# A conditioned four-layer block on eight cores: load queues, warm-up and the order of a few steps changed

### What is the reference?

```python
# x: (64, 64, 256), cond: (64, 64); everything float32
# layer 0: conditioned norm, gated FFN, quantised down projection
scale = cond @ norm_w.T + 1.0
h = x * (scale[:, None, :] * rsqrt(mean(x * x) + 1e-6))
val, gate = split(h @ up_w.T, 2)
h = val * gelu(gate)
x = act_quant(h) @ weight_quant(down_w).T + x
# layer 1: adaptive norm, 16-head attention, then swiglu FFN (1024 wide)
x = x + a_alpha * attention(gamma * rmsnorm(x) + beta)
x = x + f_alpha * swiglu(gamma2 * rmsnorm(x) + beta2)
# layer 2: layernorm plus tanh(cond @ lin_w.T + lin_b)
# layer 3: adapter, whose weights are made from the condition
Wd_b = Wd + ((cond @ Wdd.T + bdd) * 0.1).reshape(B, 128, 256)
Wu_b = Wu + ((cond @ Wdu.T + bdu) * 0.1).reshape(B, 256, 128)
x = x + relu(x @ Wd_b + bd) @ Wu_b + bu
```

### Which lines change?

The small conditioning load moves to the head of SyncE's list, and both halves of the first up quarter go to ScalarE's queue. The 14 warm-up products become 7 before and 5 after the `ct0` product. The scaling of the fourth tile comes one quarter sooner on VectorE, the third tile's split comes ahead of the second reciprocal root on GpSimd, and ScalarE's list is changed to suit. The second adapter piece is loaded ahead of the attention weights. The fourth adapter product (`hyper(3)`) and its copy out come ahead of the keys and of the third tile's quantised copy.

```diff
-WARM_UP = 14
+WARM_UP = (7, 5)
 ...
+                sp.dma_start(condw_in[:, 0:NB + D], cond_w[:, 0:NB + D]).then_inc(cond_in_ld, 16)
                 load_x_t(0)
-                sp.dma_start(up_in(0, 0), w_up[0][:, 0:512]).then_inc(up_first_ld, 16)
-                sp.dma_start(up_in(0, 1), w_up[0][:, 512:1024]).then_inc(up_ld[0], 16)
                 load_x(0)
 ...
                 load_hyper(0)
+                load_hyper(1)
                 sp.dma_start(wb[:, :, :, :].rearrange("p a c d -> p (a c d)"), w_attn).then_inc(wb_ld, 16)
-                load_hyper(1)
                 load_hyper(2)
 ...
                 split_up(3)
+                split_a(2)
                 rsqrt_a(1)
-                split_a(2)
                 split_a(3)
 ...
             def _(act):
-                act.dma_start(condw_in[:, 0:NB + D], cond_w[:, 0:NB + D]).then_inc(cond_in_ld, 16)
+                act.dma_start(up_in(0, 0), w_up[0][:, 0:512]).then_inc(up_first_ld, 16)
+                act.dma_start(up_in(0, 1), w_up[0][:, 512:1024]).then_inc(up_ld[0], 16)
 ...
                 gelu_of(1, 1)
+                a_high(2)
                 gelu_of(0, 2)
-                a_high(2)
-                gelu_of(1, 2)
                 a_high(3)
                 act.wait_ge(x_ld[1], 16)
                 squares(2, sq_first)
+                gelu_of(1, 2)
+                squares(3, sq_first)
                 gelu_of(0, 3)
-                squares(3, sq_first)
 ...
+                hyper_out(3)
                 quants(2)
                 quants_out(2)
                 quants(3)
                 queries_out(0)
-                hyper_out(3)
                 values_out(0)
 ...
                     if q == 1:
                         a_scale(2)
-                    if q == 2:
                         a_scale(3)
 ...
             def _(pe):
+                def warm_up(part):
+                    for _ in range(WARM_UP[part]):
+                        pe.matmul(bank_h[:, :], quant[:, 0, 0:P], quant[:, 0, 0:512], start=True, stop=True)
+
 ...
-                for _ in range(WARM_UP):
-                    pe.matmul(bank_h[:, :], quant[:, 0, 0:P], quant[:, 0, 0:512], start=True, stop=True)
+                warm_up(0)
                 pe.wait_ge(cond_in_ld, 16)
                 for c in range(DC):
                     ins = pe.matmul(ct0_ps[:, c], ...)
                 ins.then_inc(ct0_done, 1)
+                warm_up(1)
 ...
                 hyper(2)
+                hyper(3)
 
                 keys(0)
                 quants_turn(2)
                 queries(0)
-                hyper(3)
                 a_down(2)
```

### What did one profiled run look like?

The page is one execution under the profiler, slowest core; times in us unless marked ns, Lnnn a source line. Parts: engine busy times, 40 slices in busy tenths (PEclk is TensorE's granted clock), DMA queues, the critical chain, the costliest instruction groups (busy, mean ns, idle before and its releaser), DMA issues.

```text
span 158.5 us, 2857 instructions; the slowest of 8 cores (153.8 to 158.5 us)
## 1 busy us (share of the span) xinstructions
PE 135.5 (85%) x1082; PEld 99.0 (62%) x1082; DVE 93.1 (59%) x177; ACT 77.5 (49%) x158; POOL 53.7 (34%) x65
## 2 busy tenths in 40 slices
PE   7859995999969995922999999869999998997862
PEld 2347854757538652412586567447999898996651
DVE  0164696998597328970096676387366488633520
ACT  3095439674554699607335452765434334333341
POOL 3045536400200005944840000203315247998300
PEclk9965999999999999595799999999999999999999
DMA  6799999954959879999679999970429500000012
GB/s 109 216 325 248 241 424 325 306 203 147 294 157 240 296 246 347 238 311 245 203 273 269 351 357 296 312 269 0 72 50 314 167 4 4 0 0 4 0 66 70
DMA packets 10159, 31.69 MB, mean 200 GB/s; under 512 B 1440, under 2 KB 5088, under 8 KB 7456
## 3 DMA queue, kind: packets, MB, share of 16 engines
q1 hardware_dynamic: 10064, 31.42, 65.0%
q10 hardware_dynamic: 80, 0.07, 0.5%
HBM read 28.34 MB, written 2.62 MB: 195 GB/s over the span
## 4 chain that ended last, share of the span: by engine, by line
PE 55%; DVE 15%; DMA 13%; ACT 7%; issue 5%; SPq 2%; POOL 1%; POOLq 0%; DVEq 0%; ACTq 0%
PE bank_h L1094 7%; PE bank_u L75 6%; PE bank_u L77 5%; PE bank_u L76 5%; DMA ring<-w_ffn 5%; DMA ring<-w_up 4%; DMA v_bd<-v_raw 4%; PE bank_u L1114 2%; PE bank_g L1114 2%; PE bank_g L1209 2%; DVE prod L746 2%; DVE prod L771 2%; PE bank_p L77 2%; PE bank_p L75 2%; PE bank_p L76 2%
## 5 line engine op out<-in xcount | busy, mean ns | idle before, releaser
L1094 PE MATMUL bank_h<-ring,small 128*32 128x512 f32 x128 | 18.7, 655 | 2.2 <-ACT hy_out L532 2.0
L404 POOL TENSOR_SCALAR mean_sq<-sumsq 128x2 f32<-128x2 f32 x6 | 1.1, 191 | 54.4 <-ACT xn L489 53.9
L457 POOL TENSOR_TENSOR act_lo<-act_f,act_hi 128x256 fp32r<-128x256 f32 x16 | 11.8, 738 | 21.4 <-ACT act_hi L680 21.4
L450 POOL TENSOR_TENSOR wc_lo<-ring,wc_hi 128x1024 fp32r<-128x1024 f32 x6 | 14.1, 2360 | 5.1 <-ACT wc_hi L540 4.9
L75 PE MATMUL bank_u<-wa_hi,a_hi 128*128 128x512 f32 x22 | 10.4, 474 | 2.7 <-ACT a_hi L500 2.7
L532 ACT ACTIVATE hy_out<-bank_h 128x512 f32<-128x512 f32 x16 | 9.5, 592 | 6.0 <-PE bank_h L1094 6.0
L680 ACT ACTIVATE act_hi<-act_f 128x256 fp32r<-128x256 f32 x16 | 6.7, 418 | 8.9 <-DVE act_f L957 8.9
L616 ACT ACTIVATE prob<-prob 128x512 f32<-128x512 f32 x8 | 5.0, 629 | 12.0 <-DVE prob L889 12.0
L75 PE MATMUL bank_u<-h_hi,wc_hi 128*128 128x256 f32 x32 | 9.3, 292 | 1.3 <-ACT h_hi L544 1.0
L76 PE MATMUL bank_u<-wa_lo,a_hi 128*128 128x512 f32 x22 | 9.6, 438 | 0.0
L77 PE MATMUL bank_u<-wa_hi,a_lo 128*128 128x512 f32 x22 | 9.6, 437 | 0.0
(11 more groups left out here) (194 smaller groups left out, 385.6 us busy)
## 6 DMA issues: line engine op xcount, KB each, us to landing
ring<-w_hyper SPq DMA_DIRECT2D x16, 1024.0 KB, 8.6
ring<-w_ffn SPq DMA_DIRECT2D x3, 1024.0 KB, 8.6
adapter_weights<-hy_out SPq DMA_DIRECT2D x32, 64.0 KB, 4.2
ring<-w_up SPq DMA_DIRECT2D x3, 512.0 KB, 9.3
ring<-w_down SPq DMA_DIRECT2D x1, 1024.0 KB, 13.6
wb<-w_attn SPq DMA_DIRECT2D x1, 1024.0 KB, 17.9
wd<-adapter_weights SPq DMA_DIRECT2D x2, 512.0 KB, 6.8
wu<-adapter_weights SPq DMA_DIRECT2D x2, 512.0 KB, 7.9
```

The source lines that it names most:

```text
L450: pool.tensor_tensor(wc_lo[:, i, cols], slot_of(FFN_PIECE[i])[:, cols], wc_hi[:, i, cols].bitcast(F32), ALU.subtract).then_inc(ffn_lo_made, 1)
L457: pool.tensor_tensor(act_lo[:, m], act_f[:, m % 2], act_hi[:, m].bitcast(F32), ALU.subtract).then_inc(act_lo_made, 1)
L1094: ins = pe.matmul(bank_h[32 * j:32 * (j + 1), :], cond2[:, :], slot_of(HYPER_PIECE[k])[:, j * 512:(j + 1) * 512], start=True, stop=True)
```

### How fast was the old version?

| | before |
|---|---|
| median of 3 runs | 160.16 us |
| the profiled execution's own time | 160.27 us |
| span of the slowest core (core 7) | 158.5 us |
| spans of the other cores | 153.8 to 157.2 us |
| TensorE busy | 135.5 us (85%) |
| VectorE, ScalarE, GpSimd busy | 93.1, 77.5, 53.7 us |
| mean granted clock, core 7 | 0.946 |

### Faster or slower?

Run time went down by 0.68%.

The changed kernel takes 159.69 us against 160.56 us for the kernel before (medians of 20 executions each). The ratio is 0.9932 with a 95% interval of 0.9909 to 0.9954, so about 1.1 us is gained: clear of the noise, under 2%, and less than a third of the 3.5 us that were forecast. Ratios here leave out the executions in which the cores of a die ran longer at a lower granted clock (up to 172.31 us), which the medians include.

A forecast was written before the change was run, and what follows sets the result against it. The prediction took the kernel to be bound by TensorE fed late, then by one TensorE order that also paces the ring. It summed 0.5 + 1 + 0.3 + 0.8 + 0.9 = 3.5 us off 160.2 to 156.7 us, range 153.4 to 159.6.

The forecast's parts named there:

- The third tile's orders: Third tile: taking its split ahead of the root and its scaling earlier shortens the chain through VectorE, 0.3 us.
- The new head: Start of the kernel: the up quarter landing sooner and the split warm-up together, 1.5 us in the sum.
- The first up quarter lands sooner: Start of the kernel: issued from ScalarE's queue about 0.45 us sooner, the quarter lands about that much sooner, 0.5 us.
- its way to end slower: Up halves delay the turned x, first product 1 us later at low clock, adapter product holds keys: 162 us; chance 0.04.
- The split warm-up keeps the clock up: First up products: idle cut to about 1 us, full clock about one third of the way through, 1 us back.
- The adapter product fits into the wait for the normalised tile: Ahead of the keys: about 1.06 us of work fills TensorE's 1.5 us wait, keys about 0.3 us later; 0.8 us gained.
- Shorter backlog ahead of the values: Values' transfer, awaited 5.9 us by TensorE: first FFN load issued 4 to 5 us sooner shortens its backlog, 0.9 us.
- It stays to the end: Later stages: they are TensorE's own work, so the summed 3.5 us stays to the end, 156.7 us.
- later terms: Behind the head: third tile's orders 0.3 us, adapter product 0.8 us, shorter backlog 0.9 us.

### Why was the prediction wrong: 3.5 us forecast, 1.1 us measured?

The time fell 0.7% (ratio 0.9932, interval 0.9909 to 0.9954). The main cause is in two places. The third tile's orders (its split sooner on GpSimd, a scaling sooner on VectorE, ScalarE's list to suit) take TensorE's wait for that tile's split and a collision of VectorE with GpSimd off the path to the keys: with these orders put back the kernel took 1.0031 of the time before (0.999 to 1.0072). And the fourth adapter product, moved ahead of the keys, lets the scores come sooner and lets the first FFN load start about 5 us sooner, so that the values land sooner: the kernel before with this order alone took 0.9955 (0.992 to 0.9989), and the changed kernel with the FFN load, and the stores behind it, held at their old place 0.9984 (0.9945 to 1.0024). The new head, on which the prediction counted for 1.5 us, brings nothing: with the old head put back it was 0.9949 (0.9907 to 0.9992).

- **The first up quarter lands sooner: 0.5 us. This step failed.** The quarter did land sooner, much more than forecast: its copy started at 3.6 to 4.4 us on all cores, against 5.2 to 8.0 us. But I took the limit from the chain of the slowest core, where the quarter was late (8.0 us). On the other seven cores of the kernel before, the quarter was not what the start waited for: on all eight, VectorE's first scaling began 0.04 us after the conditioning was ready, which the 14 warm-up products set. The change made the conditioning ready at 6.1 instead of 7.2 us (medians), and then x was late: it was issued at 1.36 us instead of 0.72 us, behind the conditioning and beside both up halves, took 6.0 us to land instead of 3.3 us, and the scaling waited 0.76 to 2.07 us for it. The first product moved from 9.02 to 9.27 us (median of the cores). With x issued first the conditioning was the late one, and the scaling began at 8.7 us. The Trainium skill, "DMA: Bandwidth & Descriptors", section "Issuing engines are not separate DMA queues", says that transfers from different engines run on the same 16 transfer engines and interleave. By that rule, what the quarter gains, its neighbours lose, and the traces agree. The late x is what the prediction named as its way to end slower. It came, at a price of 0.25 us in the median core here, and of 1.1 and 1.2 us in two more kernels with this head (10.1 and 10.2 us against 9.02 us).
- **The split warm-up keeps the clock up: 1 us. This step failed too.** It shortened the idle ahead of the first product from 2.7 to 1.5 us on the slowest cores. But on seven of the eight cores the five products behind the wait still came at 0.40 to 0.43 us, at 1.2 GHz, and on the eighth they came at 0.22 us and a wait of 2.9 us followed: every core ran 8 to 13 up products at 0.43 us. Before, the unbroken 14 reached the full clock on six cores, three cores kept it through the gap, and 0 to 8 products were slow on all but one core. The split therefore gives slow products where there had been fewer. With the warm-up whole and everything else as changed the kernel took 0.9976 (0.9942 to 1.0009), so undoing the split alone wins nothing either.
- **The third tile's orders: 0.3 us. Right in sign, too small.** The earlier split that I counted is real: it ends TensorE's wait of 0.9 to 1.6 us ahead of that tile's first product. I had not seen that the orders also let GpSimd finish filling `v_bd` (1.8 us) before VectorE rounds the first tile. That rounding had taken 1.85 to 2.51 us on the eight cores and takes 0.75 us now. I had read the 2.51 us in the chain and not asked why the same work of another tile took 0.73 us further down in it. The two go together. The rounding began 16.6 us behind the first up product before and 16.3 us with the orders and the old head. Still long, it would have held the first turning of a quantised copy about where it was; with the rounding short but the split late, only the wait of at most 0.26 us that stood directly ahead of that turning would have gone (an estimate from TensorE's waits). A new wait of 1.33 us for the down weights' absolute sums takes much of it back, and 0.6 to 0.7 us is left to the keys. How much of that reaches the end differs. With the new head, putting the orders back cost 0.99% (1.0031 against 0.9932, from different sets of executions), about 1.6 us with more than half a us of doubt either way. With the old head, having them, and the second adapter piece earlier, on top of the adapter product gave 0.9949 against 0.9955.
- **The adapter product fits into the wait for the normalised tile: 0.8 us off all that follows. Right up to the scores.** With this order alone the keys came 0.35 us later (0.3 forecast), and the first scores come 8.25 instead of 9.3 us behind them, so 0.7 us is left. But all that follows has to pass TensorE's wait for the values (4.2 to 6.4 us on the cores of the kernel before). With the FFN load held the scores still came 0.7 us sooner by this count, and the first product with the values did not (62.8 us after the first up product, 62.6 us before).
- **Shorter backlog ahead of the values: 0.9 us. Right in sign, too large beside the term above.** The keys to the first product with the values took 25.9 us before and 24.4 us after, and 25.8 us with the FFN load held. But 1.05 us of these 1.5 us is the adapter product itself, no longer between the keys and the issue of the values' transfer (17.3 us before, 16.3 us after). From that issue to the first use the median core went from 8.3 to 7.8 us. The two terms stood in the sum with 1.7 us. The order that they describe, tried alone, was worth 0.7 us of the time (0.2 to 1.3).
- **It stays to the end. This failed in part.** From the first product with the values to the end it took 84.9 us against 84.4 us, with the granted clock back at full 1 us later behind the wait.

So of the later terms, 2.0 us in the sum, the third tile's came out above its size ahead of the keys and the adapter's two together below it, and the head, 1.5 us in the sum, came out at nothing or worse. How much worse stays open. The kernel with the adapter order alone took 0.9955 and the third tile's orders are worth about 1% with the new head; if both simply added, the whole would be near 0.986, so the head and the load order would cost the rest, up to 1.2 us. But putting the old head back gave 0.9949, no gain over 0.9932, with intervals that overlap, so they do not simply add. The traces side with a cost: three profiles with the new head as it stands have the first product at 9.3, 10.1 and 10.2 us, three with the old one at 9.0, 9.1 and 9.1 us. The earlier load of the second adapter piece was not tried by itself. Nor was the fill of `v_bd` moved alone, so that it is the collision, and not another part of the same reordering, that lengthens the rounding rests on the rounding's rows on all cores.

### What carries over to other kernels?

Read the limit of a stage from all cores before a term is built on it; the slowest core of one execution had an exceptional transfer, and its chain named a load that seven cores did not wait for. When one input is brought forward, name what its neighbours on the transfer engines lose, and which of the inputs is then last. And when the same instruction takes 0.75 us in one place and 2.5 us in another, look at what the other engines do at that moment. And when two terms of a sum both end in the same wait, here the one for the values, ask what is left of each behind it.

### What did the runs show of the hardware?

- A VectorE operation with a scalar over 128x1024 in float32 took 0.75 us alone and 1.85 to 2.51 us when it began in GpSimd's last split or in the fill of 1.81 us behind it. The fill kept its own duration (1.80 to 1.82 us in both cases); VectorE's operation ended 0.55 us after the fill did, whether it had started early in it or ahead of it. The Trainium skill, "SBUF — State Buffer", section "Who interferes with whom", says that such an operation in its two-port mode and a GpSimd instruction take one shared pair of ports in turns, and that the other one blocks fully. The traces agree, with one thing more: VectorE did not get in between GpSimd's split and its fill.
- The record of the granted clock reads 1.00 in the changed kernel's first 16 us on the slowest core, while its 128x512 products took 0.43 us there and 0.23 us later. The products' own spacing tells which of the two clocks (1.2 or 2.4 GHz) the engine had.
- Of the 14 unbroken warm-up products of the kernel before, the last came at 0.22 us on six cores and at 0.43 us on two. In the changed kernel, with 7 products and 5 more that began 1.6 to 3.9 us behind the start of the seventh, the last came at 0.43 us on seven cores and at 0.22 us on one.
- With x issued first, the four cores with 1 to 5 up products at the lower clock took 18.8 to 18.9 us from the first product to the first turning, the four with 6 to 9 took 19.1 to 19.6 us. In the order of before that stretch was 19.9 to 20.2 us whether 0 or 8 products were slow, and 21.3 us with 14. Fewer slow products do not always shorten it: with the old head put back, two of the three cores without any took 20.2 and 20.4 us, with waits for the up weights' remainders from VectorE and GpSimd, and the five with 7 or 8 took 19.3 to 19.4 us.
